# Sign combinations made from the resident signs during the first FFN's first half pass, and convolution statistics in the first three column groups

## The diff under test

VectorE makes the 32 combinations in the first FFN's first half pass, two in each unit ahead of that unit's epilogue, from the sign tiles in the ring (in the first column group in its second and third unit). A ring slot's reload then waits for its combination too, SyncE stores the combinations among the residual rows, and the loads of signs and the waits after the first FFN go. In the convolution, for tiles 1 to 12, the next tile's statistics are taken at column groups 0 to 2 instead of 2 to 4, and its transposes stand at group 5 instead of 6.

```diff
--- before.py
+++ after.py
@@ -159,8 +159,6 @@
     g.part = [at(f"part{k}", E0 + 10752 + 2048 * k, [128, 512], F32) for k in range(2)]
     g.pair = [at("pair0", Q, [128, 512], BF16), at("pair1", Q + 1024, [128, 512], BF16),
               at("pair2", E0 + 14848, [128, 512], BF16)]
-    g.sgn_lo = [at(f"sgn_lo{k}", R + 49152 + 4096 * k, [128, 2048], FP8) for k in range(2)]
-    g.sgn_hi = [at(f"sgn_hi{k}", R + 51200 + 4096 * k, [128, 2048], FP8) for k in range(2)]
     g.cmb = [at(f"cmb{k}", R + 57344 + 4096 * k, [128, 4096], FP8) for k in range(2)]
     g.op = [at(f"op{k}", R + 4096 * k, [128, 4096], FP8) for k in range(RING)]
     home = (1, 1.5, 3, 3.5, 5, 5.5, 7, 7.5, 0, 0.5, 2, 2.5)
@@ -229,7 +227,6 @@
     g.s_ln = sem("s_ln")
     g.s_cv = sem("s_cv")
     g.s_ce = sem("s_ce")
-    g.s_cl = [sem(f"s_cl{k}") for k in range(2)]
     g.s_cs = [sem(f"s_cs{k}") for k in range(2)]
     g.s_cd = sem("s_cd")
     g.s_sr = sem("s_sr")
@@ -571,7 +568,7 @@
                 load_bias(0)
             if i >= 1 and og == 1:
                 transpose_x(ln2_event(i - 1), g.act[i - 1])
-            if 1 <= i < 15 and og == 6:
+            if 1 <= i < 15 and og == (5 if i in SHARED else 6):
                 e.wait_ge(g.s_cv, 8 * i)
                 transpose_x(ln1_event(i + 1), g.lnT[(i + 1) % 2])
             e.wait_ge(g.s_ce, 8 * i + og + 1)
@@ -592,6 +589,10 @@
     def slot_stored(M):
         e.wait_ge(g.s_st[row_buf(M)], 16 * row_use(M))
 
+    def store_combination(n):
+        e.wait_ge(g.s_cd, n + 1)
+        e.dma_start(out=g.w_cmb.ap()[n // 4, n % 4], in_=g.cmb[n % 2][:]).then_inc(g.s_cs[n % 2], 16)
+
     e.wait_ge(g.s_cv, 128)
     for M in range(4):
         e.wait_ge(g.s_rs[xbuf(M)], 128 * (M // 3 + 1))
@@ -603,6 +604,10 @@
             load_bias(M // 8 + 1)
         e.wait_ge(g.s_ep, M + 1)
         e.dma_start(out=g.r_scr.ap()[i, og], in_=g.rch[M % 4][:]).then_inc(g.s_st[M % 4], 16)
+        if M < 64 and (M in (4, 6) or M >= 8 and M % 4 == 0):
+            n = 4 * og + (2 if M % 8 > 4 or M >= 8 and M % 8 == 4 else 0)
+            store_combination(n)
+            store_combination(n + 1)
         if 1 <= M <= 124:
             slot_stored(M - 1)
             e.wait_ge(g.s_bn, M)
@@ -614,24 +619,6 @@
         slot_stored(M)
     e.wait_ge(g.s_bn, 128)
 
-    def store_combination(n):
-        e.wait_ge(g.s_cd, n + 1)
-        e.dma_start(out=g.w_cmb.ap()[n // 4, n % 4], in_=g.cmb[n % 2][:]).then_inc(g.s_cs[n % 2], 16)
-
-    e.wait_ge(g.s_ep, 128)
-    e.wait_ge(g.s_lq, 32)
-    e.wait_ge(g.s_tp, 64)
-    for k in range(RING):
-        e.wait_ge(g.s_sd[k], 16 * first_uses(k))
-    for n in range(32):
-        og, gr = divmod(n, 4)
-        if n >= 2:
-            e.wait_ge(g.s_cd, n - 1)
-        e.dma_start(out=g.sgn_lo[n % 2][:], in_=g.w_sgn.ap()[og, gr]).then_inc(g.s_cl[n % 2], 16)
-        e.dma_start(out=g.sgn_hi[n % 2][:], in_=g.w_sgn.ap()[og, gr + 4]).then_inc(g.s_cl[n % 2], 16)
-        if n >= 1:
-            store_combination(n - 1)
-    store_combination(31)
     e.wait_ge(g.s_fin, 64)
     load_bias(16)
     for M in range(128, 136):
@@ -785,6 +772,7 @@
                 e.wait_ge(g.s_acc, 8 * (fo + 1))
             if last < 64:
                 e.wait_ge(g.s_sd[last % RING], 16 * (last // RING + 1))
+                e.wait_ge(g.s_cd, 4 * fo + fg % 4 + 1)
         if m < 64:
             e.dma_start(out=g.ring[k][:], in_=g.wffn_pk.ap()[og, gr]).then_inc(g.s_w1[k], 16)
         else:
@@ -1072,6 +1060,7 @@
                     k = 2 * t + h + 1
                     if t == 0:
                         e.wait_ge(g.s_tr[h], 16 * 32)
+                        e.wait_ge(g.s_cs[h], 256)
                         e.wait_ge(g.s_rh, 16 * k)
                         e.activation(g.lnb[:, h * 2048:(h + 1) * 2048], g.rh[0][:], AF.Identity,
                                      bias=g.lnst[:, 4:5], scale=g.lnst[:, 3:4]).then_inc(g.s_lh, 1)
@@ -1396,7 +1385,7 @@
     for i in range(NI):
         for og in range(NOG):
             conv_epilogue(i, og)
-            s = og - (2 if i in SHARED else 3)
+            s = og - (0 if i in SHARED else 3)
             if 0 <= s <= 2 and 1 <= i < 15:
                 x_stats(i + 1, (0, 2, 5)[s], (2, 5, 8)[s])
             if 1 <= i < 15 and og == 5:
@@ -1454,6 +1443,23 @@
             if off == 6 and t % 2 == 1:
                 pair_difference(t // 2)
 
+    def combine_signs(n):
+        k = n % 2
+        m = 8 * (n // 4) + n % 4
+        lo = g.sgn[m % RING].ap().rearrange("p (a f) -> p a f", a=4)
+        hi = g.sgn[(m + 4) % RING].ap().rearrange("p (a f) -> p a f", a=4)
+        b11, b12, b21, b22 = lo[:, :, 0:256], lo[:, :, 256:512], hi[:, :, 0:256], hi[:, :, 256:512]
+        t = [g.cmb[k].ap()[:, 1024 * c:1024 * (c + 1)].rearrange("p (a f) -> p a f", a=4) for c in range(4)]
+        e.wait_ge(g.s_sg, m + 5)
+        if n < 2:
+            e.wait_ge(g.s_tr[n], 16 * 32)
+        else:
+            e.wait_ge(g.s_cs[k], 16 * (n // 2))
+        step(e.tensor_sub(t[0], b12, b11, saturate=False))
+        step(e.tensor_sub(t[1], b22, t[0], saturate=False))
+        step(e.tensor_sub(t[2], b22, b12, saturate=False))
+        e.tensor_sub(t[3], b21, t[1], saturate=False).then_inc(g.s_cd, 1)
+
     U = ffn_units(1)
     H = 0
     for n, (og, tiles, banks) in enumerate(U):
@@ -1462,12 +1468,19 @@
         if n == 0:
             for gi in range(8):
                 in_scale(14, g.act[14], gi, 7)
+        if not second and og:
+            combine_signs(4 * og + (2 if tiles[0] else 0))
+            combine_signs(4 * og + (3 if tiles[0] else 1))
         if n == 1:
             route_max(15)
             route_norm(15)
+            combine_signs(0)
+            combine_signs(1)
         if n == 2:
             for gi in range(8):
                 in_scale(15, g.act[15], gi, in_bank(15, gi))
+            combine_signs(2)
+            combine_signs(3)
         if second and og < 7:
             for k in range(8 * len(tiles)):
                 first_half_piece(H)
@@ -1500,23 +1513,6 @@
         e.wait_ge(g.s_te[1], 30 + h + 1)
         cols = slice(2048 * h, 2048 * (h + 1))
         e.tensor_sub(g.act[14][:, cols], g.act[15][:, cols], g.act[14][:, cols]).then_inc(g.s_df, 1)
-
-    for n in range(32):
-        k = n % 2
-        lo = g.sgn_lo[k].ap().rearrange("p (a f) -> p a f", a=4)
-        hi = g.sgn_hi[k].ap().rearrange("p (a f) -> p a f", a=4)
-        b11, b12, b21, b22 = lo[:, :, 0:256], lo[:, :, 256:512], hi[:, :, 0:256], hi[:, :, 256:512]
-        t = [g.cmb[k].ap()[:, 1024 * c:1024 * (c + 1)].rearrange("p (a f) -> p a f", a=4) for c in range(4)]
-        e.wait_ge(g.s_cl[k], 32 * (n // 2 + 1))
-        if n >= 2:
-            e.wait_ge(g.s_cs[k], 16 * (n // 2))
-        step(e.tensor_sub(t[0], b12, b11, saturate=False))
-        step(e.tensor_sub(t[1], b22, t[0], saturate=False))
-        step(e.tensor_sub(t[2], b22, b12, saturate=False))
-        e.tensor_sub(t[3], b21, t[1], saturate=False).then_inc(g.s_cd, 1)
-    e.wait_ge(g.s_cd, 32)
-    e.wait_ge(g.s_cs[0], 256)
-    e.wait_ge(g.s_cs[1], 256)
 
     e.wait_ge(g.s_ke, 32)
     e.wait_ge(g.s_tp, 4 * 16)
```

## What the kernel has to compute

```python
# x: (2, 8192, 4096) f32; three residual stages after a global convolution
x = x + conv(layernorm(x))          # S4 kernel K of length 4096 along the last axis, plus D * u
x = x + ffn(layernorm(x))           # first FFN
x = x + attention(layernorm(x))     # sequence axis of length 2: a softmax over one or two entries
x = x + ffn(layernorm(x))           # second FFN, same weights

def ffn(x):                         # 4096 -> 4096, sign weights, 8 experts only scale
    routing = softmax(x @ gate_w.T)
    in_scale, out_scale = routing @ in_channel_scale, routing @ out_channel_scale
    return (x * in_scale) @ sign(weight).T * out_scale + bias
```

## Where the time went without the edit

| | |
|---|---|
| measured, 3 runs | median 3856.39 us, 3851.82 to 4095.72 |
| the profiled execution | 3848.3 us; its slowest core spans 3846.7 us, the others 3814.7 to 3846.6 |
| PE, DVE, ACT, POOL busy | 96%, 45%, 21%, 19% |
| granted TensorE clock, mean of the core | 0.989 |
| GpSimd's load of a weight slot, `ring<-wffn_pk` x64 | 512.0 KB each, 13.7 us from issue to landing |
| ScalarE's signs of a slot, L1013 x64 | 1917 ns each |
| matmul of the first FFN, L1857 x4096 | 128x512, 912.5 us in all |

### One profiled run, no edit

One profiled execution on the slowest core, in us unless ns is written; L12 is line 12 of the kernel. 1 busy time (PEld: TensorE's weight loads), 2 busy tenths in 40 slices (PEclk: granted clock), 3 DMA queues, 4 the chain that ended last, 5 costly groups with the idle time before them and its releaser, 6 DMA issues.

```text
span 3846.7 us, 60762 instructions; the slowest of 8 cores (3814.7 to 3846.7 us)
## 1 busy us (share of the span) xinstructions
PE 3703.1 (96%) x21464; PEld 1888.5 (49%) x21464; DVE 1734.7 (45%) x2830; ACT 801.9 (21%) x1100; POOL 719.4 (19%) x887
## 2 busy tenths in 40 slices
PE   6999999999999998997999999999989999999998
PEld 3444444444444444443444444444444444468887
DVE  4777743433443454664222222232255344455555
ACT  4565444333111114000000000000033111111111
POOL 3333102211101100000000015443510010111110
PEclk9999999999999999998999999999999999999999
DMA  5898879878555457895444456786774544445552
GB/s 153 211 240 214 218 159 201 190 187 197 164 158 160 146 159 200 212 215 125 73 77 72 77 101 158 181 197 168 174 233 146 174 146 149 147 140 177 182 176 91
DMA packets 383431, 629.70 MB, mean 164 GB/s; under 512 B 163650, under 2 KB 165122, under 8 KB 381090
## 3 DMA queue, kind: packets, MB, share of 16 engines
q1 hardware_dynamic: 285074, 347.71, 29.7%
q0 software_dynamic: 63760, 211.01, 27.8%
q10 hardware_dynamic: 34304, 67.12, 5.4%
HBM read 551.44 MB, written 167.78 MB: 187 GB/s over the span
## 4 chain that ended last, share of the span: by engine, by line
PE 76%; DMA 9%; DVE 8%; issue 3%; ACT 2%; POOL 1%; SPq 0%; DVEq 0%; ACTq 0%; POOLq 0%
PE PB L1857 32%; PE PB L1931 14%; PE PB L2056 10%; PE PB L2152 8%; DMA sgn_hi<-w_sgn 3%; PE PB L1817 3%; PE PB L2075 3%; DMA lnT<-lnb 2%; DMA rch<-r_scr 2%; PE PB L1871 1%; DMA rq<-r_scr 1%; DVE st L1300 1%; PE PB L1763 1%; ACT lnb L946 1%; POOL wtmp L823 1%
## 5 line engine op out<-in xcount | busy, mean ns | idle before, releaser
L1857 PE MATMUL PB<-sgn,act 128*128 128x512 fp8e4 x4096 | 912.5, 380 | 2.1 <-DVE act L1393 1.1
L1931 PE MATMUL PB<-act,wa 128*128 128x512 bf16 x3584 | 785.5, 381 | 1.1 <-DVE rch L1434 1.1
L1857 PEld LDWEIGHTS PB<-sgn,act 128*128 128x128 bf16 x4096 | 389.4, 98 | 464.1 <-issue 13.6
L1931 PEld LDWEIGHTS PB<-act,wa 128*128 128x128 bf16 x3584 | 352.0, 98 | 427.0 <-issue 9.3
L1857 PE MATMUL PB<-half,act 128*128 128x512 fp8e4 x2048 | 453.2, 380 | 0.0
L2056 PE MATMUL PB<-ring,act 128*128 128x512 bf16 x2048 | 449.6, 379 | 0.1
L2056 PEld LDWEIGHTS PB<-ring,act 128*128 128x128 bf16 x2048 | 198.0, 98 | 233.9 <-issue 0.6
L1857 PEld LDWEIGHTS PB<-half,act 128*128 128x128 bf16 x2048 | 197.3, 98 | 234.1 <-issue 6.5
L1427 DVE TENSOR_TENSOR PB<-PB,osc 128x512 f32<-128x512 f32 x192 | 133.4, 695 | 367.5 <-PE PB L1857 367.5
L1017 ACT CAST osc<-PB 128x512 bf16<-128x512 f32 x186 | 97.0, 594 | 767.6 <-PE PB L1779 767.6
L1817 PE MATMUL PB<-ttoep,lnT 128*128 128x512 bf16 (+3 forms) x1152 | 231.9, 351 | 18.1 <-DMA lnT<-lnb 15.3
(11 more groups left out here) (182 smaller groups left out, 3354.5 us busy)
## 6 DMA issues: line engine op xcount, KB each, us to landing
rch<-r_scr SPq DMA_DIRECT2D x352, 256.0 KB, 4.7
r_scr<-rch SPq DMA_DIRECT2D x256, 256.0 KB, 4.6
wa<-wqkv_pk POOLq DMA_DIRECT2D x112, 512.0 KB, 5.2
xb<-x_in SPq DMA_DIRECT2D x16, 2048.0 KB, 11.0
r_scr<-xb SPq DMA_DIRECT2D x128, 256.0 KB, 3.2
ring<-wffn_pk POOLq DMA_DIRECT2D x64, 512.0 KB, 13.7
rh<-r_scr ACTq DMA_DIRECT2D x32, 1024.0 KB, 5.9
rq<-r_scr ACTq DMA_DIRECT2D x64, 512.0 KB, 5.7
```

The costliest lines, as they stand in the source:

```text
L1857: mm = e.matmul(PB[b][:], z[:, c * 128:(c + 1) * 128], w[:, cc * 512:(cc + 1) * 512], start=(c == 0), stop=(c == CH - 1))
L1931: mm = e.matmul(PB[a_order(h, hp) % 6][:], g.wa[a_slot(n)][:, cc * 128:(cc + 1) * 128], mov, start=(c == 0), stop=(c == CH - 1))
```

## A guess before measuring

The prediction took TensorE to bound the kernel, so only its waits could be won: 3854 - 23.2 (old place) - 8 (convolution) + 17 (first column group) = about 3840 us, range 3820 to 3864.

## Timing with the edit

Change in run time: +1.6%.

The kernel after takes 3916.0 us in the median (3909.88 us the lowest), against 3856.39 us before: the ratio is 1.0155, 95% interval 1.0138 to 1.0173. That is about 60 us slower, where 14 us faster were forecast. The profiled execution spans 3908.3 us on its slowest core. (A minority of executions, in which one die ran at a visibly lower clock, count in the medians but are left out of every ratio here.)

A forecast was written before the change was run, and what follows sets the result against it.

The forecast's parts named there:

- a steady unit keeps some 5 us free: Steady units, about 27 us: after an 11 us epilogue and 10.6 us of combinations VectorE keeps some 5 us; no steady loss.
- The rival named beforehand: Combinations delay 14 further units by 3 us each, VectorE awaiting buffer stores or late signs: about 3882 us; no separate chance.
- The old place: Attention's first heads: TensorE's 21.19 us wait and about 2.0 us of slower matmuls behind it go, 23.2 us won.
- The first column group: Short second and third units: epilogues pushed later, about 10 and 2 us lost, third slot's late reload 5; 17 us lost.
- The convolution: Of 10.5 us of waits for the transposed next tile, statistics two groups earlier should win 8 us.

## Afterwards

### Why the prediction was wrong, and which of its terms held

**The main cause.** The change made the kernel 60 us slower because SyncE issues the two combination stores of a unit, 1 MB, ahead of the load of that unit's fourth residual row. In the second unit of each column group, where GpSimd's loads and stores of signs fill the DMA engines (77% of their time in the one looked at), that row came 19.6 us after its issue instead of 12.4 (18.4 to 21.1 us in six units against 11.3 to 13.5). Its epilogue frees the bank that TensorE needs for the next scales, so TensorE waited 59.1 us in six waits between 630 and 1010 us, and behind each the matmuls ran slower for a while (granted 0.50 for 4 us behind the one that ends at 889 us). With the same stores issued just behind that load the kernel took 3869.3 us, 1.16% less of the time before: 45 of the 60 us hang on this order alone. Without the stores it took 3856.4 us, as before the change. In the first units (GpSimd's share was 9% in the one looked at), the same load behind the same two stores took 5.9 to 6.4 us and TensorE did not wait, but for the one right behind the first column group (14.2 us). So the order costs as much as this where the DMA engines are full; that second condition is read from the trace and was not varied in a run.

The Trainium skill, "DMA: Bandwidth & Descriptors", section "Queues, rings and completion order", says that on each DMA engine the descriptors of one issuing engine's queue are consumed in ring order. By that rule, a row load issued behind 1 MB of stores starts behind them; the run with the order turned round agrees, 10.5 to 14.5 us in the second units against 18.4 to 21.1.

**The step that failed: that a steady unit keeps some 5 us free, and so has no steady loss.** The forecast added up VectorE's busy time (11 us of epilogue and 10.6 us of combinations in a unit of 27 us) and took the rest as slack. As far as VectorE goes that was right. With the stores left out and every combination still made there, TensorE was busy for 217.4 of 220 us in the steady units; and with the stores in place and the combinations cut to a sixteenth the kernel still took 3911.9 us. But the slack that counted was the row's. The trace before showed it: VectorE waited 6.58 us for that row, and TensorE asked for the bank 0.46 us before it was free. The row then came 7.2 us later (19.6 against 12.4) and TensorE's wait grew by 8.5 us (8.98 against 0.46). The forecast gave the stores no term and did not ask what stood behind them in SyncE's queue: with their order turned round 45 us came back, and without them some 60.

**The rival named beforehand** was that each unit is delayed by waits for the buffers' stores or for late signs, 3882 us. The direction was right and the mechanism was not: in the half pass after, VectorE waited 116.6 us for rows, for signs ahead of a combination 7.7 us once, and never for a buffer's store. With nearly all ring slots reloaded without waiting for combinations, the time stayed at 3913.9 us. With the stores issued behind the load, waits for the buffers' stores do appear, 29.0 us of VectorE's time in eight waits.

**The old place, forecast 23.2 us won.** Held in size, within the noise: with the combinations left out of the kernel before it took 3836.4 us, 18 us less by the ratio (0.9953, 0.9933 to 0.9973). The 21.19 us wait at the attention's first head is gone in the kernel after as well (1.1 us of short waits stand there in both).

**The first column group, forecast 17 us lost.** Held in size: in the trace after, TensorE waits there 6.93 us for the second unit's banks (forecast 10), 2.66 us for the third's (2), and 0.97 and 1.86 us for late signs (5), 12.4 us in all where the kernel before has no wait, and the first 8 matmuls behind the longest wait take 3.59 us where 8 take 1.90 us later:

```profile
570.81 0.62 PE L1775 MATMUL PB<-ocs,routT 8*128 8x512 bf16 x4 [6.93 <-DVE rch L1423]
571.36 3.59 PE L1853 MATMUL PB<-sgn,act 128*128 128x512 fp8e4 x8
...
578.42 1.90 PE L1853 MATMUL PB<-sgn,act 128*128 128x512 fp8e4 x8
...
599.39 0.40 PE L1775 MATMUL PB<-ocs,routT 8*128 8x512 bf16 x4 [2.66 <-DVE rch L1423]
```

From the runs: the kernel after without stores stands at 0.9993 of the time before, the kernel before without combinations at 0.9953, and the difference, which holds the convolution's part too, is 0.40% or 15 us, with some 12 us of doubt.

**The convolution, forecast 8 us won.** Not seen: that part alone gave 0.9996 (0.9963 to 1.0029), about 1.5 us and inside the noise. TensorE's waits for the transposed tile are no shorter with the statistics two groups earlier (14.6 us against 12.2, the mean of the cores, and 18.5 with that part alone). What failed here is the premise that late statistics make the transposed tile late. In the traces a transpose takes 5.9 us from issue to landing after and 5.2 before, in the median; what holds it back was not tried, and the cause stays open.

**The account**, by the differences of these ratios on 3856 us, which close by construction, each with some 8 to 12 us of doubt: order of the stores +45 us, the rest of what the stores cost +18, first column group with the convolution's part +15, old place -18; together +60. The forecast had +17 for the first column group, -8 for the convolution, -23 for the old place, and for the stores nothing.

Of the clock: the 9 us wait that ends at 889 us was followed by a stretch at half the granted clock (0.50 from 889 to 893 us, 0.89 in the 7 us after it), which added 2.8 us, and behind all seven long waits of the pass 128 matmuls took 1.8 to 2.9 us more than the 27.80 elsewhere. The Trainium skill, "TensorE: Matmul & The Clock Gate", section "Part 1: The HAM clock gate", says that an idle array falls to 1.2 GHz, half of its full 2.4. The trace agrees, 0.50 behind the wait and 1.00 ahead of it. One column group thus grew from some 57 us to 67.6 to 69.5 (the distance between VectorE's waits for that row).

### What to carry to other kernels

Before more transfers go into a queue, look at what stands behind them there: a small load on the path that frees a bank must be issued ahead of a large store that nobody waits for, above all where other queues fill the DMA engines at that time. Slack is read from the last waits of the chain (how long before TensorE's request did the bank come free?), not from the busy share of the engine that does the work. A wait of an idle engine for a DMA that costs nothing today, 6.6 us here, is a warning that the next delay on that DMA may be paid in full: here 7.2 us more for the row became 8.5 us more of TensorE's wait.

### What the runs showed of the hardware that was not expected

The time from issue to use of one 256 KB row load, in the second units of the column groups: 11.3 to 13.5 us with nothing large ahead of it, 18.4 to 21.1 us behind two stores of 512 KB on the same engine's queue, and 10.5 to 14.5 us with those stores behind it. In the first units, behind the same two stores but with GpSimd's queue at 9% of the DMA engines' time instead of 77%, it was 5.9 to 6.4 us (five of six; the one right behind the first column group had 14.2). The median of all transfers of rows, loads and stores, between 630 and 1010 us told nothing of the order (6.0 us before, 8.8 after and 8.9 with the order turned round). Only every fourth row load has the stores ahead of it, and of those every second one decides.

And GpSimd's 148.9 us of waits for combinations ahead of the ring loads cost nothing beside this: with all but 43.2 us of them taken away the time was 1.0151 of before, against 1.0155.
